# Second expert stage: the last sequence's routing in pieces of one to four operations over its tile steps

### What is the reference?

```python
def _L0_ffn_ref(x, Wg, W1, W2, W3):
    TOP_K = 2
    B, S, D = x.shape
    E = Wg.shape[0]                                   # 8 experts, hidden size 352
    xt = x.reshape(B * S, D)                          # 4096 tokens of 128 numbers
    scores = xt @ Wg.T
    topk_scores, topk_idx = jax.lax.top_k(scores, TOP_K)
    gate = jax.nn.silu(jnp.einsum('td,ehd->teh', xt, W1))
    up = jnp.einsum('td,ehd->teh', xt, W2)
    y = jnp.einsum('teh,edh->ted', gate * up, W3)
    onehot = jax.nn.one_hot(topk_idx, E, dtype=x.dtype)
    w = jnp.einsum('tke,tk->te', onehot, topk_scores)
    return jnp.einsum('te,ted->td', w, y).reshape(B, S, D)
...
x = L0_attn_a_x                                       # (8, 512, 128) float32
x = x + _L0_attn_a_ref(_layernorm(x, axis=-1), ...)
x = x + _L0_ffn_ref(_layernorm(x, axis=-1), L0_ffn_Wg, L0_ffn_W1, L0_ffn_W2, L0_ffn_W3)
x = x + _L0_attn_b_ref(_layernorm(x, axis=-1), ...)   # 16 heads
x = x + _L0_ffn_ref(_layernorm(x, axis=-1), L0_ffn_Wg, L0_ffn_W1, L0_ffn_W2, L0_ffn_W3)
return x
```

### Which lines change?

The blocks `route_rank`, `route_place`, `late_sizes`, `late_firsts` and `late_facts`, each of which stood in one step of this stage, become pieces of one to four operations. There is one piece a step, behind the low part of the turned tile and ahead of the hidden product, over steps 10 to 13 and 15 to 30. The operations that empty the shared bank (`route_turned` on ACT; `route_scored`, `last_counted`, `plan_table` on DVE) now stand behind the gate's SiLU on ACT and behind the hidden product on DVE, ahead of the part that splits the hidden rows. The steps themselves move: APPLIED from 5 to 3, DOUBLED from 9 to 7, TURNED from 11 to 8, SCORED from 12 to 9, COUNTED from 15 to 14, TOLD from 20 to 31, SENT from 12 to 13. The operations and their shapes are the same.

```diff
@@ -27,6 +27,7 @@
 OLD = NB - 2
 EARLY = -(-(OLD * T * NK - NE * (P - 1)) // P)
 SENT_THERE = 6
+APPLIED, DOUBLED, TURNED, SCORED, RANKED, COUNTED, PLANNED, TOLD, SENT = 3, 7, 8, 9, 10, 14, 17, 31, 13
 OLD_DONE = OLD * T * NK // P + NE
 CAP = NB * T
 ROW = D + 2
...
-def late_sizes(nc, dve, g, rt, rg):
-
...
-def late_firsts(nc, dve, g, rt):
...
-def late_facts(nc, dve, g, rt):
...
+def last_ranked(nc, dve, g, rt, rg, b, s):
+
+
+    step = s - RANKED
+    other = rt.scores[:].rearrange("p (t j) -> p t j", t=QT).unsqueeze(2).to_broadcast([P, QT, NE, NE])
+    this = rt.scores[:].rearrange("p (t e) -> p t e", t=QT).unsqueeze(3).to_broadcast([P, QT, NE, NE])
+    by4 = lambda a: a[:].rearrange("p (t e) j -> p t e j", t=QT)
+    if step == 0:
+        dve.wait_ge(rg.lo_done, rg.lo["scores", b])
+        nc.vector.tensor_tensor(by4(rt.apart), other, this, ALU.subtract).then_inc(rt.ranking, 1)
+    if step == 1:
+        dve.wait_ge(rt.ranking, b * 3 + 1)
+        nc.vector.tensor_tensor(by4(rt.better), by4(rt.apart), g.bar[:].unsqueeze(1).to_broadcast([P, QT, NE, NE]),
+                                ALU.is_ge).then_inc(rt.ranking, 1)
+    if step == 2:
+        dve.wait_ge(rt.ranking, b * 3 + 2)
+        nc.vector.tensor_reduce(rt.rank[:], rt.better[:], AX.X, ALU.add).then_inc(rt.ranking, 1)
+    if step == 3:
+        dve.wait_ge(rt.ranking, b * 3 + 3)
+        nc.vector.tensor_scalar(rt.taken[:, 0:QT * NE], rt.rank[:], float(NK), None, ALU.is_lt).then_inc(rt.taken_done, 1)
+        nc.vector.tensor_tensor(rt.chosen[:], rt.rank[:].unsqueeze(1).to_broadcast([P, NK, QT * NE]), g.choice[:],
+                                ALU.is_equal).then_inc(rt.placing, 1)
+
+
+def last_counted(nc, dve, g, rt, rg, b):
+
+
+    key = ("counts", b)
+    bank = rg.of(key)
+    ring_filled(dve, rg, key)
+    nc.vector.tensor_tensor(rt.place[:], bank[:, 0:QT * NE].rearrange("p (t e) -> p t e", e=NE),
+                            rt.base[:, b, :].unsqueeze(1).to_broadcast([P, QT, NE]), ALU.add).then_inc(rt.placing, 1)
+    nc.vector.tensor_tensor(rt.base[:, b + 1, :], bank[:, QT * NE:(QT + 1) * NE], rt.base[:, b, :],
+                            ALU.add).then_inc(rg.lo_done, 1)
+
+
+def last_placed(nc, dve, g, rt, b, s):
+
+
+    rows = rt.rows[b % rt.buffers]
+    if s == COUNTED + 1:
+        dve.wait_ge(rt.placing, b * 5 + 2)
+        nc.vector.tensor_tensor(rt.of_score[:], rt.chosen[:], rt.scores[:].unsqueeze(1).to_broadcast([P, NK, QT * NE]),
+                                ALU.mult).then_inc(rt.placing, 1)
+        nc.vector.tensor_tensor(rt.of_place[:], rt.chosen[:],
+                                rt.place[:].rearrange("p t e -> p (t e)").unsqueeze(1).to_broadcast([P, NK, QT * NE]),
+                                ALU.mult).then_inc(rt.placing, 1)
+    if s == COUNTED + 2:
+        dve.wait_ge(rt.placing, b * 5 + 4)
+        nc.vector.tensor_reduce(rows[:, :, :, GATE], rt.of_score[:].rearrange("p k (t e) -> p k t e", e=NE), AX.X,
+                                ALU.add).then_inc(rt.placing, 1)
+        with nc.allow_low_precision(reason="sums of whole numbers below 2**24"):
+            nc.vector.tensor_reduce(rt.slot[b % rt.buffers][:],
+                                    rt.of_place[:].rearrange("p k (t e) -> p (k t) e", e=NE), AX.X,
+                                    ALU.add).then_inc(rt.slot_done, 1)
+
+
+def last_planned(nc, dve, g, rt, rg, s):
+
+
+    part = s - PLANNED
+    step = rt.late_step
+    if part == 0:
+        dve.wait_ge(rg.lo_done, rg.lo["counts", NB - 1])
+        nc.vector.tensor_copy(rt.size[:, 0, :], rt.tiles[:]).then_inc(step, 1)
+        nc.vector.tensor_copy(rt.start[:, 1, :], rt.tiles[:]).then_inc(step, 1)
+        nc.vector.memset(rt.start[:, 0, :], 0.0).then_inc(step, 1)
+        nc.vector.tensor_tensor(rt.count[:], rt.base[:, NB, :], g.expert_row[:], ALU.subtract).then_inc(step, 1)
+    if part == 1:
+        dve.wait_ge(step, 4)
+        nc.vector.tensor_tensor(rt.over, per(rt.count[:]), g.steps[:].unsqueeze(1).to_broadcast([P, NE, CAP // P]),
+                                ALU.is_gt).then_inc(step, 1)
+    if part == 2:
+        dve.wait_ge(step, 5)
+        nc.vector.tensor_reduce(rt.tiles[:], rt.over, AX.X, ALU.add).then_inc(step, 1)
...
+    if part == 10:
+        dve.wait_ge(step, 20)
+        nc.vector.scalar_tensor_tensor(rt.late_inside[:], rt.late_nth[:], 0.0, rt.late_below[:], ALU.is_ge,
+                                       ALU.mult).then_inc(step, 1)
+        nc.vector.scalar_tensor_tensor(rt.late_facts[:, 1, :, :], rt.start[:], float(P), each(g.expert_row), ALU.mult,
+                                       ALU.add).then_inc(step, 1)
+    if part == 11:
+        nc.vector.scalar_tensor_tensor(rt.late_facts[:, 2, :, :], rt.start[:], -float(P), each(rt.count), ALU.mult,
+                                       ALU.add).then_inc(step, 1)
+        dve.wait_ge(step, 23)
+        nc.vector.tensor_tensor(kinds(rt.late_own), kinds(rt.late_facts),
+                                rt.late_inside[:].rearrange("p g e -> p (g e)").unsqueeze(1).to_broadcast([P, 3, 3 * NE]),
+                                ALU.mult).then_inc(step, 1)
+    if part == 12:
+        dve.wait_ge(step, 24)
+        nc.vector.tensor_reduce(rt.fact[:], kinds(rt.late_own), AX.X, ALU.add).then_inc(step, 1)
+    if part == 13:
+        dve.wait_ge(step, 25)
+        nc.vector.tensor_tensor(rt.spread[:], g.ident[:].unsqueeze(1).to_broadcast([P, 3, P]),
+                                rt.fact[:].unsqueeze(2).to_broadcast([P, 3, P]), ALU.mult).then_inc(rt.spread_done, 1)
@@ -1307,7 +1368,6 @@
         rg = Ring(nc, ctx, f"{name}_ring", 1,
                   [] if rt is None else [("rows", last_seq), ("scores", last_seq), ("counts", last_seq), ("table", 0)], split_by)
         turn_bank = rg.bank[0]
-        APPLIED, DOUBLED, TURNED, SCORED, RANKED, COUNTED, SIZED, PLACED, TOLD, SENT = 5, 9, 11, 12, 13, 15, 17, 18, 20, 12
         gate_bank = [pb(f"gate_bank{i}") for i in range(2)]
         up_bank = [pb(f"up_bank{i}") for i in range(2)]
         hid_bank = [pb(f"hid_bank{i}") for i in range(2)]
@@ -1471,27 +1531,28 @@
                     act.wait_ge(xs_turned, s + 1)
                     wait(act, up_full, s - 2)
                     nc.scalar.activation(xs_parts[s % 3][0][:], turn_bank[:, 0:P], ACT.Copy).then_inc(xs_hi_done, 1)
+                if rt is not None and s == APPLIED:
+                    rows_free(act, rt, last_seq)
+                    act.wait_ge(rt.m.shift_done, NB)
+                if rt is not None and APPLIED <= s < APPLIED + QT:
+                    t = s - APPLIED
+                    nc.scalar.activation(rt.rows[last_seq % rt.buffers][:, 0, t, 0:D], g.x_tok[:, tile(last_seq, t), :],
+                                         ACT.Identity, bias=rt.m.shift[:, t:t + 1],
+                                         scale=rt.m.rstd[:, t:t + 1]).then_inc(rt.m.applied, 1)
+                if rt is not None and s == DOUBLED:
+                    route_double(nc, act, g, rt, last_seq)
                 i = s - 1
                 if 0 <= i < NT:
                     act.wait_ge(gate_full, i + 1)
                     wait(act, hidden_done, i - 1)
                     nc.scalar.activation(act_gate[i % 2][:], gate_bank[i % 2][:, 0:EH], ACT.Silu).then_inc(silu_done, 1)
+                if rt is not None and s == TURNED:
+                    route_turned(nc, act, g, rt, rg, last_seq)
                 i = s - 2
                 if 0 <= i < NT:
                     act.wait_ge(hid_turned, i + 1)
                     wait(act, y_full, i - 2)
                     nc.scalar.activation(hid_parts[i % 3][0][:], hid_bank[i % 2][:, 0:HW], ACT.Copy).then_inc(hid_hi_done, 1)
-                if rt is not None and s == APPLIED:
-                    rows_free(act, rt, last_seq)
-                    act.wait_ge(rt.m.shift_done, NB)
-                if rt is not None and APPLIED <= s < APPLIED + QT:
-                    t = s - APPLIED
-                    nc.scalar.activation(rt.rows[0][:, 0, t, 0:D], g.x_tok[:, tile(last_seq, t), :], ACT.Identity,
-                                         bias=rt.m.shift[:, t:t + 1], scale=rt.m.rstd[:, t:t + 1]).then_inc(rt.m.applied, 1)
-                if rt is not None and s == DOUBLED:
-                    route_double(nc, act, g, rt, last_seq)
-                if rt is not None and s == TURNED:
-                    route_turned(nc, act, g, rt, rg, last_seq)
             if out is not None:
                 for nth, b in enumerate(ADDED):
                     act.wait_ge(added, nth + 1)
@@ -1511,6 +1572,12 @@
                     dve.wait_ge(xs_hi_done, s + 1)
                     hi, lo = xs_parts[s % 3]
                     nc.vector.tensor_tensor(lo[:], turn_bank[:, 0:P], hi[:].bitcast(F32), ALU.subtract).then_inc(xs_lo_done, 1)
+                if rt is not None and s == 1:
+                    shift(nc, dve, g, rt.m, last_seq)
+                if rt is not None and s < NT:
```

(83 more changed lines are left out.)

### What does the profiler show before the change?

How to read it: one execution, slowest core, us unless ns; L and a number is a source line. 1 busy time by engine, 2 the same in 40 slices (tenths; PEclk the granted TensorE clock), 3 DMA queues, 4 the chain that set the end, 5 groups by cost and what they waited for, 6 DMA issues and landing times. The chain is left out here.

```text
span 1331.6 us, 27482 instructions
## 1 busy us (share of the span) xinstructions
PE 1181.1 (89%) x7987; PEld 955.6 (72%) x7987; DVE 922.9 (69%) x2511; ACT 783.4 (59%) x2186; POOL 681.5 (51%) x886
## 2 busy tenths in 40 slices
PE   4998559999389999999999999999999996879993
PEld 3777459999267777777767767777776774769993
DVE  4987648778256676776767767767768664667876
ACT  3555434444167777777776776777766674524441
POOL 2266724444234554664665754755744655235444
PEclk9989579999689999999999999999999999999997
DMA  9981112221087666676776766766755762212234
GB/s 276 378 151 53 41 48 63 59 62 50 21 182 157 145 146 132 149 164 126 152 164 128 156 150 135 155 151 144 154 124 123 155 130 51 59 39 72 62 100 153
DMA packets 110366, 165.12 MB, mean 124 GB/s; under 512 B 40164, under 2 KB 67695, under 8 KB 110224
## 3 DMA queue, kind: packets, MB, share of 16 engines
q1 hardware_dynamic: 97360, 144.34, 47.8%
q0 software_dynamic: 8640, 16.93, 3.8%
q10 hardware_dynamic: 4224, 2.10, 0.5%
HBM read 26.59 MB, written 36.96 MB: 48 GB/s over the span
## 5 line engine op out<-in xcount | busy, mean ns | idle before, releaser
L1726 POOL TENSOR_TENSOR b_probs<-b_probs,b_recip 128x128 f32<-128x128 f32 (+3 forms) x512 | 354.8, 723 | 264.5 <-DVE b_recip L1949 263.8
L490 ACT ACTIVATE b_probs<-b_s_bank,b_neg_max 128x256 f32<-128x256 f32 (+3 forms) x512 | 265.7, 529 | 46.9 <-DVE b_neg_max L482 43.4
L482 DVE TENSOR_REDUCE b_neg_max<-b_s_bank 128x1 f32<-128x256 f32 (+3 forms) x512 | 219.7, 481 | 44.8 <-PE b_s_bank L474 44.5
L1573 POOL DMA_INDIRECT y_rows<-f_y_sb,f_dest x142 | 139.2, 980 | 196.6 <-DVE f_y_sb L1525 186.8
L1781 PE MATMUL b_s_bank<-b_stack 128*128 128x256 f32 (+3 forms) x1024 | 194.1, 332 | 6.9 <-DMA b_stack<-b_qk 4.4
L429 PE MATMUL b_ring<-ident,b_probs 128*128 128x128 f32 x1280 | 174.2, 274 | 5.2 <-ACT b_v L358 2.5
L358 ACT ACTIVATE b_pt<-b_ring 128x512 f32<-128x512 f32 (+1 forms) x192 | 94.3, 525 | 123.3 <-PE b_ring L429 123.3
L429 PEld LDWEIGHTS b_ring<-ident,b_probs 128*128 128x128 f32 x1280 | 144.9, 141 | 30.3 <-issue 6.8
L1483 ACT ACTIVATE f_hid_hi<-f_hid_bank 128x384 fp32r<-128x384 f32 x142 | 69.8, 492 | 164.0 <-PE f_hid_bank L1426 164.0
L1781 PEld LDWEIGHTS b_s_bank<-b_stack 128*128 128x128 f32 x1024 | 146.5, 190 | 25.1 <-issue 12.7
L499 PE MATMUL b_pv_bank<-b_pt,b_v 128*64 128x512 f32 (+3 forms) x1024 | 152.0, 439 | 1.3 <-ACT b_pt L358 1.3
(11 more groups left out here) (345 smaller groups left out, 2643.1 us busy)
## 6 DMA issues: line engine op xcount, KB each, us to landing
b_stack<-b_qk SPq DMA_DIRECT2D x128, 384.0 KB, 3.7
b_stack<-b_qk SPq DMA_DIRECT2D x128, 256.0 KB, 4.5
x_sorted<-a_blank SPq DMA_DIRECT2D x64, 260.0 KB, 5.7
b_stack<-b_qk SPq DMA_DIRECT2D x128, 128.0 KB, 3.9
f_xs<-x_sorted SPq DMA_DIRECT2D x142, 65.0 KB, 1.8
b_yc<-y_rows SPq DMA_DIRECT2D x16, 256.0 KB, 3.6
f_yc<-y_rows SPq DMA_DIRECT2D x16, 256.0 KB, 5.0
y_rows<-f_y_sb,f_dest POOLq DMA_INDIRECT x142
```

Of the source, the lines that this page charges most:

```text
L482: nc.vector.tensor_reduce(sc.neg_max[:, i:i + 1], s_tile(sc, i), AX.X, ALU.max, negate=True).then_inc(sc.max_done, 1)
L490: nc.scalar.activation(probs[:, P_AT[i]:P_AT[i] + (i + 1) * P], s_tile(sc, i), ACT.Exp, bias=sc.neg_max[:, i:i + 1], accum_out=sums[:, i:i ...
L1573: nc.gpsimd.indirect_dma_start(out=g.y_rows, out_offset=bass.IndirectOffsetOnAxis(dest[:, i:i + 1], 0), in_=y_sb[i % NY][:], in_offset=Non ...
L1726: nc.gpsimd.tensor_tensor(part, part, recip[:, i:i + 1].to_broadcast([P, (i + 1) * P]), ALU.mult).then_inc(probs_done, 1)
```

### How long did it take before?

| what | us |
| --- | --- |
| time before, median of 3 runs | 1337.57 (1334.7 to 1338.54) |
| the profiled execution's own time | 1333.68 |
| its span | 1331.6 |
| PE busy | 1181.1 (89%) |
| DVE busy | 922.9 (69%) |
| ACT busy | 783.4 (59%) |
| POOL busy | 681.5 (51%) |

### Faster or slower?

Run time went down by 1.4%.

The changed kernel takes 1318.56 us (median of three executions, 1317.61 to 1318.91) against 1337.57 us before. The ratio is 0.9861, with a 95% interval of 0.9836 to 0.9886: 19.0 us less. The profiled execution took 1317.61 us with a span of 1315.7 us, 15.9 us less than the span before.

What follows compares the result with a forecast made beforehand. The prediction took TensorE to bound the second expert stage. Routing of 20.2 us would fall to 3 + 2 + 2 = 7 us, so 1337.6 - 13 = 1324.6 us, with a range of 1319.5 to 1331.

Steps and rivals of the forecast that it cites:

- TensorE bounds the stage, and the whole stretch lies on the path to the end: Second expert stage: TensorE busy 13.02 of 13.22 us nearby; only its steps follow the stretch, so time saved there shortens the end.
- The turn of the next tile waits until the bank is emptied, and a long block holds up the next tile's low part: Last sequence's routing: TensorE idles 1.39 us for the shared bank, and 1.36 and 1.90 us behind a long VectorE block.
- About 7 us of routing stay: After the change: 3 us of routing products, 2 us of their low-part waits, 2 us of delayed down-bank releases.
- feared delay of the down product: Strongest opposite case: pieces delay it up to 0.85 us in 20 steps, ending near 1339.4 us; chance of slower 0.04.
- The gain is 13 us: Whole kernel: routing cost of 20.2 us falls to 7 us, taking about 13 us off 1337.6 us.
- 20.2 us of routing: From 1156 to 1201 us: 44.38 us less eleven plain steps of 24.2 us, the claimed cost of the last sequence's routing.
- The clock would stay at 1.00: In the routing stretch: with the idle time gone, the granted clock was expected at 1.00 in place of 0.92.

### Why the time fell, and why by more than was forecast

The main cause is that TensorE, which sets the pace of the second expert stage, no longer waits for the routing of the last sequence. The stretch of 26 steps that holds this routing fell from 76.94 to 62.23 us, and two kinds of wait went, which the runs separate. With the bank that routing and tile turns share emptied early, and nothing else changed, the kernel took 1327.44 against 1335.78 us, 8.3 us less. With the routing blocks cut into pieces (and the routing's steps renumbered) and the bank still emptied late, it took 1328.71 us, 7.1 us less. With both it took 1319.27 us, 16.5 us less. So the parts nearly add, and neither is the cause alone.

Point by point:

- *TensorE bounds the stage, and the whole stretch lies on the path to the end.* Right. In the stretch it is busy for 59.68 of 62.23 us after, and 14.7 of the 15.9 us by which the two traced spans differ lie in the stretch.
- *The turn of the next tile waits until the bank is emptied, and a long block holds up the next tile's low part.* Right, and shown by moving each part alone: with the late emptying put back, the turn waits 1.11, 1.32, 1.39 and 1.81 us again behind the four routing products; with the early emptying alone these go, and waits of 1.35 and 1.30 us for a low part stay. In the kernel before, the copy of the scores that empties the bank stands behind the hidden rows' low part, and the turn follows the copy:

```profile
1163.71 0.56 DVE L1531 TENSOR_TENSOR f_hid_lo<-f_hid_bank,f_hid_hi 128x384 fp32r<-128x384 f32 x1 [0.44 <-ACT f_hid_hi L1483]
1164.19 0.18 DVE L646 COPY b_r_scores<-f_ring 128x32 f32<-128x32 f32 x1
1164.47 0.30 PE L1402 MATMUL f_ring<-ident,f_xs 128*128 128x128 f32 x1 [1.32 <-issue]
```

In the kernel after, it stands right behind the product, and the turn has no wait:

```profile
1153.20 0.19 DVE L647 COPY b_r_scores<-f_ring 128x32 f32<-128x32 f32 x1 [0.66 <-PE f_ring L638]
1154.09 0.27 PE L1462 MATMUL f_ring<-ident,f_xs 128*128 128x128 f32 x1
```

The Trainium skill, "PSUM — Partial Sum Buffer", section "Engine vs sequencer instructions", says that the queues of ScalarE and VectorE are strict first in, first out and that matmuls start in program order. The trace agrees: the copy of 0.18 us ran only behind the hidden rows' low part, which stood ahead of it in VectorE's program, and no later matmul ran ahead of the waiting turn.

- *About 7 us of routing stay: four products with their waits, 5 us, and 2 us for pieces that delay the release of the down bank.* Wrong in size, by two terms that pull against each other. The steps that begin at the low parts of tiles 8, 9, 14 and 31 take 3.60, 3.64, 3.59 and 3.71 us where a plain step takes 2.18 us (76.20 us for 35 steps behind the stretch in the kernel before), which makes 5.8 us. The pieces cost nothing: the 16 steps from the low part of tile 15 to that of tile 31, each with a piece, take 34.64 us, or 2.17 us each. So the feared delay of the down product by up to 0.85 us a step did not come. What stays is 62.23 - 26 x 2.18 = 5.6 us.
- *The gain is 13 us, 20.2 us of routing less 7 us, and comes off the median of 1337.6 us.* This is the step that failed: the mechanism stands, and the gain was sized too small. It was 19.0 us by the first three executions of each kernel, and 16.5 us by a larger sample of 17 and 5. The 20.2 us fit the execution they were read from (76.94 - 26 x 2.18 = 20.3 us), but they are one execution's, of 1333.68 us, and were taken off a median 3.9 us above it. Two more traces of before show the same stretch at 77.06 and 79.51 us, at granted clocks of 0.93 and 0.89 in place of 0.96. Against the mean of the three (77.84 us) the stretch gains 15.6 us, and against the longest 17.3 us, where the first trace gives 14.7 us. The measured time is 6.0 us below the forecast of 1324.6 us. Of these, 2.5 us did not come again in the larger sample (19.0 - 16.5). Of the other 3.5 us, 1.4 us are routing that was thought to stay (5.6 in place of 7 us), 0.3 us are rounding, 0.9 us are what the stretch takes longer in the mean of three traces than in the first, and 0.9 us (16.5 - 15.6) are not placed in the stretch. The start of the stage, behind unchanged code, varies by more than that between traces (1130.55 to 1132.79 us in those of before).
- *The clock would stay at 1.00.* Right: both traces of after show 1.00 over the whole stretch.

How the clock enters is best read from windows of the kernel before, in its first trace and in its second (columns: stretch, its length, busy us and instructions of PE, PEld, DVE, ACT, POOL, then the granted clock):

```profile
1160.00:1165.00 5.00, 3.68 (x26) 3.34 (x26) 2.08 (x6) 1.43 (x4) 1.51 (x2) 0.98 0.09 26
1165.00:1170.00 5.00, 5.00 (x28) 5.00 (x28) 2.24 (x6) 1.61 (x5) 0.91 (x2) 0.67 0.10 28
...
1178.00:1183.00 5.00, 4.85 (x28) 4.76 (x27) 2.64 (x7) 1.25 (x4) 1.87 (x2) 0.66 0.12 30
```

```profile
1160.00:1165.00 5.00, 3.68 (x16) 3.24 (x17) 1.53 (x6) 0.77 (x2) 0.97 (x1) 0.50 0.10 27
1165.00:1170.00 5.00, 5.00 (x23) 5.00 (x22) 2.50 (x6) 1.59 (x4) 0.97 (x1) 0.50 0.06 15
```

Of the two levels, 2.4 and 1.2 GHz, 0.50 is the lower one throughout and 0.67 a mixture. In the first trace the clock falls behind a stretch in which TensorE was busy for 3.68 of 5.00 us, and comes back. In the second it is down for ten microseconds at about the same place. The program and the waits for the bank are the same in both (1.11, 1.32, 1.39 and 1.81 us), so how much the clock takes is not a property of the program alone; that it takes something is common to all three traces of before. The Trainium skill, "TensorE: Matmul & The Clock Gate", Part 1, puts it as "the default state is throttled, and activity releases the throttle"; the windows agree, with 0.50 and 0.67 in the stretch with waits and 1.00 in the kernel after, which hardly has any.

None of the three traced executions of before (1333.68, 1334.62 and 1334.22 us) is as long as the median of 1335.78 us, so no trace shows what the stretch takes in a median one. The times on record point to the clock there too: of 37 executions of the kernel before in the later sessions, the eight with the lowest mean granted clock (0.945 to 0.947 over the whole kernel) took 1337.10 to 1340.11 us, and the ten with the highest (0.951 to 0.953) took 1332.42 to 1337.34 us, with a median of 1333.7 us. That the clock is what makes them differ, and in this stretch, is likely but not shown.

### What carries over to other kernels?

When a side chain shares a PSUM bank with the main loop of an in-order pipeline, put the operation that empties the bank directly behind the last operation that must precede it, and cut the rest of the chain to pieces about as long as the idle time of one step (here up to 0.55 us beside 0.45 us). Price such waits as the time of the disturbed steps less that of plain steps, not as the sum of the waits: with the late emptying put back, a wait of 1.39 us made its two steps 2.05 us longer even at full clock. Do it in more than one execution if the clock is below full there. Take the forecast gain off the time of the execution that the rows come from, and keep in mind that a median of others may hold more to gain: here the stretch took 76.94 to 79.51 us in three traces.

### What did the hardware show that was not expected?

The kernel before was not only slower, it also varied more. Its three first executions ranged over 3.8 us (1334.70 to 1338.54) and those of after over 1.3 us (1317.61 to 1318.91); later, 17 of before ranged over 7.7 us (1332.42 to 1340.11) and five of after over 1.5 us (1318.87 to 1320.34). In the traces the same 26 steps took 76.94, 79.51 and 77.06 us before, at granted clocks of 0.96, 0.89 and 0.93, and 62.23 and 62.21 us after, at 1.00.

The place of side work within a step also counted. Pieces of 0.2 to 0.55 us on VectorE were free behind the turned tile's low part (2.17 us a step), but cost 3.3 us in 20 steps at the end of the step, behind the hidden rows' low part (0.16 us each), though their work and their steps were the same. About 0.8 us of this lay at two routing products that waited longer for a low part; for the rest the cause is open.
